# The last stage of a mixer and mixture-of-experts kernel, moved into the periods of the experts

## The diff under test

`finish` is gone. Expert 0 still accumulates by DMA. From expert 1 on, POOL reads the expert's rows of `acc` into SBUF (`share`), DVE adds the weighted result, and POOL writes the rows back; then the same rows are normalised, added to their rows of `x1` (`x1r`, gathered by indirect DMA) and written to the output by indirect DMA. Beside that, all 8192 rows pass once in 32 units of 256 rows, two or three in the period of each of experts 1 to 14: loaded by SP, statistics on DVE, seven small operations on POOL, normalised on ACT, added on POOL, stored by SP. A row of a unit that a later expert holds is written again by that expert. The bias is put into `yb` ahead, on ACT, and DVE's taking out of the banks multiplies with the gate in the same instruction.

```diff
-        x1_ring = ctx.enter_context(nc.sbuf_tensor("x1_ring", [P, RING, GT, D], F32))
         store = WeightStore(nc, ctx, fc1_weight, fc2_weight)
         choose(nc, c, fc1_bias, store)
-        experts(nc, c, store, fc2_bias, x1_ring)
-        finish(nc, c, of, x1_ring)
+        experts(nc, c, store, fc2_bias, of)
...
+        LATE = 1
+        SPAN = E - 1 - LATE
+        units = [(e, s) for e in range(LATE, E - 1)
+                 for s in range(UNITS * (e - LATE + 1) // SPAN - UNITS * (e - LATE) // SPAN)]
+        def late(e):
+            return LATE <= e < E
+        def unit_at(e, s):
+            return units.index((e, s)) if (e, s) in units else None
+        def loaded_in_slot(s, e):
+            return sum(unit_at(k, s) is not None for k in range(LATE, e + 1))
+        def acc_settled(eng, e):
+            if late(e):
+                eng.wait_ge(l_written, 16 * CT * (e - LATE + 1))
+            else:
+                need(eng, shared, 16 * CT * (e + 1))
...
+            def load_unit(e, s):
+                u = unit_at(e, s)
+                if u is not None:
+                    acc_settled(sp, e - 1)
+                    need(sp, u_out[s], 16 * loaded_in_slot(s, e - 1))
+                    sp.dma_start(u_ac[:, s], acc_u[u]).then_inc(u_in[s], 16)
+                    sp.dma_start(u_x[:, s], x1_u[u]).then_inc(u_in[s], 16)
...
+            def store_unit(e, s):
+                u = unit_at(e, s)
+                if u is not None:
+                    need(sp, u_summed, UT * (u + 1))
+                    need(sp, l_fixed, 16 * CT * (e - LATE))
+                    sp.dma_start(out_u[u], u_x[:, s]).then_inc(u_out[s], 16)
...
+            for e in range(E):
+                if e == 0:
+                    sp.dma_start(b2[:, 0], b2v[0]).then_inc(b2_in[0], 16)
+                    sp.dma_start(b2[:, 1], b2v[1]).then_inc(b2_in[1], 16)
+                quarter(e, 2)
+                store_unit(e - 1, 0)
+                store_unit(e - 1, 1)
+                quarter(e, 3)
+                load_unit(e, 0)
+                if not final(e):
+                    if e > 0:
+                        need(sp, y_read, CT * e)
+                        sp.dma_start(b2[:, (e + 1) % 2], b2v[e + 1]).then_inc(b2_in[(e + 1) % 2], 16)
+                    quarter(e + 1, 0)
+                store_unit(e - 1, 2)
+                if not final(e):
+                    load_unit(e, 1)
+                    quarter(e + 1, 1)
+                    load_unit(e, 2)
+            for s in range(3):
+                sp.wait_ge(u_out[s], 16 * loaded_in_slot(s, E - 1))
...
+            def norm_late(e, tiles):
+                act.wait_ge(l_scaled, e - LATE + 1)
+                for t in tiles:
+                    act.activation(yb[:, t], share[:, t, 0:D], ACT.Identity, bias=l_small[:, 4, t:t + 1],
+                                   scale=l_small[:, 3, t:t + 1]).then_inc(l_normed, 1)
+            def norm_unit(e, s):
+                u = unit_at(e, s)
+                if u is not None:
+                    act.wait_ge(u_scaled, u + 1)
+                    for t in range(UT):
+                        act.activation(u_ac[:, s, t, 0:D], u_ac[:, s, t, 0:D], ACT.Identity,
+                                       bias=u_small[:, s, 4, t:t + 1], scale=u_small[:, s, 3, t:t + 1]).then_inc(u_normed, 1)
...
+            def preset(e, j, tiles):
+                act.wait_ge(b2_in[j], 16 * (e // 2 + 1))
+                act.wait_ge(gate_ready, e + 1)
+                need(act, l_summed, CT * (e - LATE))
+                if e == LATE:
+                    act.wait_ge(share_ready, CT * LATE)
+                for t in tiles:
+                    act.activation(yb[:, t], b2[:, j], ACT.Copy, scale=gate[:, j, t:t + 1]).then_inc(l_preset, 1)
...
+                        if f == 5:
+                            norm_unit(e - 1, 2)
+                        if late(e - 1):
+                            if f == 6:
+                                norm_late(e - 1, (0, 1))
+                            if f == 7:
+                                norm_late(e - 1, (2, 3))
+                        if f == 14:
+                            norm_unit(e, 0)
+                        if f == 15:
+                            norm_unit(e, 1)
+                        if late(e) and not final(e):
+                            if f == 13:
+                                preset(e, j, (0, 1))
+                            if f == 15:
+                                preset(e, j, (2, 3))
...
-                need(dve, shared, 16 * CT * (e - 1), started)
+                if late(e - 3):
+                    dve.wait_ge(l_fixed, 16 * CT * (e - 2 - LATE))
+                else:
+                    need(dve, shared, 16 * CT * min(e - 2, LATE))
...
+            def weigh(e, j, t):
+                if not final(e):
+                    dve.wait_ge(l_preset, CT * (e - LATE) + t + 1)
+                dve.wait_ge(y_done, CT * e + t + 1)
+                to = share[:, t, 0:D] if final(e) else yb[:, t]
+                ins = dve.scalar_tensor_tensor(to, c.bank[t][:], gate[:, j, t:t + 1], to, ALU.mult, ALU.add)
+                ins.then_inc(y_read, 1)
+            def add_to_rows(e, j, t):
+                if t == 0:
+                    dve.wait_ge(l_in, 16 * CT * (e - LATE + 1))
+                    dve.wait_ge(y_read, CT * (e + 1))
+                    dve.tensor_tensor(share[:, :, D], share[:, :, D], gate[:, j], ALU.add)
+                dve.tensor_tensor(share[:, t, 0:D], share[:, t, 0:D], yb[:, t], ALU.add).then_inc(l_added, 1)
...
+            def stats_late(e, tiles):
+                if final(e):
+                    dve.wait_ge(y_read, CT * e + tiles[-1] + 1)
+                else:
+                    dve.wait_ge(l_added, CT * (e - LATE) + tiles[-1] + 1)
+                for t in tiles:
+                    dve.bn_stats(l_six[:, t], share[:, t, 0:D]).then_inc(l_six_done, 1)
...
+            def stats_unit(e, s):
+                u = unit_at(e, s)
+                if u is not None:
+                    dve.wait_ge(u_in[s], 32 * loaded_in_slot(s, e))
+                    for t in range(UT):
+                        ins = dve.bn_stats(u_six[:, s, t], u_ac[:, s, t, 0:D])
+                    ins.then_inc(u_six_done, 1)
+                    dve.wait_ge(u_six_done, u + 1)
+                    for t in range(UT):
+                        ins = dve.bn_aggr(u_mv[:, s, t], u_six[:, s, t])
+                    ins.then_inc(u_stats, 1)
...
-                    add_bias(e, j)
+                        if late(e - 1):
+                            if f == 0:
+                                for t in range(3):
+                                    add_to_rows(e - 1, 1 - j, t)
+                            if f == 1:
+                                add_to_rows(e - 1, 1 - j, 3)
+                            if f == 2:
+                                stats_late(e - 1, (0, 1))
+                            if f == 3:
+                                stats_late(e - 1, (2, 3))
+                            if f == 4:
+                                aggr_late(e - 1)
+                        if f == 4:
+                            stats_unit(e - 1, 2)
+                        if f == 9:
+                            stats_unit(e, 0)
+                        if f == 10:
+                            stats_unit(e, 1)
+                            if late(e):
+                                take_gates(e, j)
+                        if final(e) and f == 13:
+                            preset_rows(e, j, (0, 1))
+                        if final(e) and f == 14:
+                            preset_rows(e, j, (2, 3))
+                    if late(e):
+                        for t in range(CT):
+                            weigh(e, j, t)
+                    else:
+                        dve.wait_ge(b2_in[j], 16 * (i + 1))
+                        add_bias(e, j)
             for i in range(PAIRS):
...
+            def write_rows(e):
+                pool.wait_ge(l_added, CT * (e - LATE + 1))
+                for s in range(3):
+                    need(pool, u_in[s], 32 * loaded_in_slot(s, e))
                 for t in range(CT):
-                    at = bass.IndirectOffsetOnAxis(ap=idx[:, j, t:t + 1], axis=0)
-                    pool.indirect_dma_start(out=gp[:, j, t], out_offset=None, in_=c.probs.ap(), in_offset=at,
-                                            bounds_check=N - 1).then_inc(gp_in, 16)
+                    pool.indirect_dma_start(out=c.acc.ap(), out_offset=rows_of(e, t), in_=share[:, t], in_offset=None,
+                                            bounds_check=N - 1).then_inc(l_written, 16)
...
+            def scalars(gates, mv, sm):
+                own.then(pool.tensor_scalar(sm(0), gates, 1e-16, 1.0, ALU.max, ALU.mult))
+                own.then(pool.tensor_tensor(sm(1), sm(0), sm(0), ALU.mult))
+                own.then(pool.tensor_scalar(sm(2), sm(1), EPS, 1.0, ALU.mult, ALU.mult))
```

(118 more changed lines are left out.)

147 lines of the change are left out of this document (38 added, 109 removed).

## The program it belongs to

```python
x = x + _layernorm(_L0_attn_ref(_layernorm(x), ...))      # this x is "x1" in the kernel
xf = _layernorm(x).reshape(8192, 512)
...
probs = jax.nn.softmax(logits, axis=-1)
_, idx = jax.lax.top_k(logits.T, 512)                     # 16 experts, 512 tokens each
xe = xn[idx]
h = jax.nn.gelu(einsum('ecd,efd->ecf', xe, fc1_weight) + fc1_bias[:, None, :], approximate=False)
y = einsum('ecf,edf->ecd', h, fc2_weight) + fc2_bias[:, None, :]
gates = jnp.take_along_axis(probs.T, idx, axis=1)
output = zeros.at[flat_idx].add(y * gates)
gate_sums = zeros.at[flat_idx].add(gates)
output = where(gate_sums > 0, output / gate_sums, output)
x = x + _layernorm(output)                                # the last stage of the kernel
```

## Where the time went without the edit

| | us |
|---|---|
| median of 3 runs | 2581.47 (2579.47 to 2582.31) |
| profiled execution, its own time | 2579.99 |
| its span in the trace | 2578.2 |
| PE busy in the span | 2247.1 (87%) |
| DVE busy | 1691.1 (66%) |
| POOL busy | 1040.6 (40%) |
| ACT busy | 1004.1 (39%) |

### Its profile

One profiled execution on the slowest core, in us unless ns is written; L12 is line 12 of the kernel. 1 busy time (PEld: TensorE's weight loads), 2 busy tenths in 40 slices (PEclk: granted clock), 3 DMA queues, 4 the chain that ended last, 5 costly groups with the idle time before them and its releaser, 6 DMA issues. The chain is left out here.

```text
span 2578.2 us, 32024 instructions
## 1 busy us (share of the span) xinstructions
PE 2247.1 (87%) x10471; PEld 1789.9 (69%) x10471; DVE 1691.1 (66%) x3173; ACT 1004.1 (39%) x1673; POOL 1040.6 (40%) x1253
## 2 busy tenths in 40 slices
PE   7998999999999206999999999999999999999500
PEld 4487777777777104888888888888888888888400
DVE  6673656556555586767777677777677776766365
ACT  4553322322332102444444444444444444444143
POOL 5612554645545402442434254334424342531144
PEclk9999999999999656999999999999999999999755
DMA  8984334334322602777767667776777776678398
GB/s 286 312 282 170 136 140 151 135 130 157 132 96 83 106 2 54 119 136 124 125 119 127 116 113 129 126 118 119 136 123 122 122 127 117 115 128 171 81 338 322
DMA packets 389198, 370.34 MB, mean 144 GB/s; under 512 B 33936, under 2 KB 301216, under 8 KB 382912
## 3 DMA queue, kind: packets, MB, share of 16 engines
q1 hardware_dynamic: 358352, 315.83, 51.9%
q0 software_dynamic: 19264, 34.63, 7.5%
q10 hardware_dynamic: 11440, 18.10, 2.0%
HBM read 265.04 MB, written 103.43 MB: 143 GB/s over the span
## 5 line engine op out<-in xcount | busy, mean ns | idle before, releaser
L1369 PE MATMUL bank<-e_w,e_hr 128*128 128x512 f32 x3072 | 740.3, 391 | 1.5 <-DVE e_hr L1503 1.4
L1369 PE MATMUL bank<-e_xet,e_w 128*128 128x512 f32 x3072 | 738.2, 390 | 3.7 <-DVE e_xet L1534 3.7
L1369 PEld LDWEIGHTS bank<-e_xet,e_w 128*128 128x128 f32 x3072 | 578.6, 188 | 124.5 <-issue 4.1
L1369 PEld LDWEIGHTS bank<-e_w,e_hr 128*128 128x128 f32 x3072 | 573.9, 188 | 122.8 <-DVE e_hr L1503 3.9
L1647 POOL DMA_INDIRECT e_xe<-xn,e_idx_part x240 | 317.7, 1324 | 451.5 <-issue 411.0
L1449 ACT ACTIVATE e_h<-bank,b 128x512 f32<-128x512 f32 x256 | 176.5, 689 | 713.1 <-PE bank L1369 713.1
L1503 DVE TENSOR_TENSOR e_hr<-e_h,e_hr 128x512 fp32r<-128x512 f32 x256 | 175.3, 685 | 340.5 <-ACT e_hr L1451 340.5
L823 PE MATMUL bank<-m_xt,w_in 128*128 128x512 f32 x1536 | 372.6, 398 | 6.1 <-DVE m_xt L1006 6.1
L823 PEld LDWEIGHTS bank<-m_xt,w_in 128*128 128x128 f32 x1536 | 287.2, 189 | 73.9 <-DVE m_xt L1006 6.3
L1442 ACT CAST e_w<-e_w1t 128x512 fp32r<-128x512 f32 x256 | 158.4, 619 | 122.4 <-DVE e_w2t L1490 122.3
L823 PE MATMUL bank<-w_out,m_yr 128*128 128x512 f32 x768 | 189.4, 402 | 2.4 <-DVE m_yr L1062 2.2
(11 more groups left out here) (244 smaller groups left out, 2445.0 us busy)
## 6 DMA issues: line engine op xcount, KB each, us to landing
e_w1n<-in_L_ffn_fc_weight_dram SPq DMA_DIRECT2D x256, 256.0 KB, 7.1
e_w2n<-in_L_ffn_fc_weight_dram SPq DMA_DIRECT2D x256, 256.0 KB
raw<-decay SPq DMA_DIRECT2D x16, 1088.0 KB, 5.7
acc<-m_zero SPq DMA_DIRECT2D x16, 1056.0 KB, 5.3
f_ac<-acc SPq DMA_DIRECT2D x16, 1056.0 KB, 7.6
xg<-in_L_attn_x_dram SPq DMA_DIRECT2D x16, 1024.0 KB, 7.4
x_turned<-at_in SPq DMA_DIRECT2D x16, 1024.0 KB, 4.9
at_in<-x_turned SPq DMA_DIRECT2D x16, 1024.0 KB, 5.3
```

What stands on the lines that cost most here:

```text
L1369: ins = pe.matmul(bank, w, m, start=first_mm and n == 0, stop=last_mm and n == len(ops) - 1)
```

## On the chip

New time over old: 1.0054, so slower.

The changed kernel takes 2594.6 us (median, 2589.7 to 2610.2) against 2581.9 us before, in runs on the same chips: a ratio of 1.0054, with a 95% interval of 1.0036 to 1.0071. It is slower by half a per cent, where I had forecast 2515 us.

What follows compares the result with a forecast made beforehand. The prediction took PE to bound the expert periods, busy 92.00 us of 92.00. It summed 2581.5 - 135 + 65 = 2511.5 us, with something for contention about 2515 us, range 2462 to 2575 us.

Steps and rivals of the forecast that it cites:

- The gain: After the last expert: the 160 us stage with PE idle goes, about 25 us stay, so 135 us leave the path.
- The cost in the periods: Before each period's last GELU: ScalarE waits for POOL's scalars, about 5 us of idle PE in 13 periods, some 65 us.
- The other way out that it named: POOL and DMA both saturate, 13 periods grow by 11 us or more, end at 2590 us; slower had chance 0.11.
- DVE's room: In the expert periods: DVE gains about 8 us of work in 88 and has that room.
- The late unit: In the periods: unit loads queue behind 2 MB of weights and may stop DVE for a few us, partly hidden.
- the other delay: At the period's end: normalisations about 4 us late behind POOL's work, about 5 us of idle PE per period.
- The DMA engines: In the expert periods: the DMA engines' busy share goes from 0.74 to about 0.95.

## Afterwards

### Why the prediction was wrong

**The main cause of the measured outcome.** Moving the last stage took 136.7 us off the end and cost 149 us ahead of it, nearly all in the expert periods (163.6 of 166.9 us in the traced execution), because DVE, whose results PE needs in every step, was stopped by what was moved in. Two things stopped it: POOL's additions of tensors in SBUF, during which DVE's operations with two SBUF inputs stood still (up to 6.1 us for one of 0.7 us, 99 us longer than usual in all), and the load of each period's second unit, queued behind 2 MB of weights (DVE waited 109.9 us for it in 14 periods). PE idled 107.6 us more for it, and its matmuls took 56.0 us longer at a lower clock. With the additions moved to DVE and that load issued earlier, the same computation took 2486.6 us instead of 2594.6. Moving the additions also relieves POOL, and how much of the gain is due to that was not measured.

**The gain: right.** The prediction said that 135 us leave the path, since about 25 us stay behind the last expert of the 160 us there were. Measured: 24.1 us stay, 136.7 us leave.

**The cost in the periods: the step that failed.** The prediction put 65 us there, 5 us in each of 13 periods, and 149 us were measured, in the traced execution 12.2 us per period where the prediction had 5. It had the wrong mechanism too. It said that ACT would wait at the end of a period for seven small POOL operations queued behind POOL's indirect transfers, and hold up the last GELU. In the changed kernel ACT waits 13.1 us in all for them, and the last two steps of a period are as long as before (5.4 and 8.2 us). The wait is real, but the other two delays hid it, since they stop PE while POOL goes on: once both were taken away or made smaller (the second unit loaded ahead of the weights, and one-input operations in place of POOL's additions, x1 left out), ACT waited 61.9 us there and these steps grew by 3.4 us, some 44 us in 13 periods. And it was not bought off by order: in that kernel (2507.5 us), putting the small operations first made the operations and writes behind them late, and it took 31 us more (2538.5 us). So POOL's order of work leaves no slack there, as the prediction had feared.

**The other way out that it named: near in number, not in cause.** The prediction gave as the strongest way to the other side that POOL and the DMA engines both saturate, a period grows by 11 us or more and the kernel ends at 2590 us. The time came out 5 us from that, but POOL was busy 63 of 100 us and the DMA engines 0.80, so neither worked without a pause, and that the number is near is chance.

**DVE's room: wrong.** The prediction added up DVE's new work, 8 us in a period of 88, and concluded that it had the room; the price of DVE standing still was a term that it put at nothing, but for the few us of the late unit. The room is there: DVE did 5.9 us per period more still in the fastest of the kernels. But a sum of busy time doesn't tell when DVE is stopped. It took POOL's additions for work of POOL alone, at 0.7 to 1.1 us each; they took 1.3 us and were time that DVE lost as well, wherever it had an operation with both inputs in SBUF to do. In the changed kernel a DVE subtraction that starts at 2171.63 us ends at 2177.57, just behind the four POOL additions of 2172.02 to 2177.01 us; by the recorded starts it had begun 0.39 us ahead of them and stood still all the same. DVE's taking out of the PSUM banks, one input of which isn't in SBUF, ran at its usual speed beside such additions (0.74 us at most). The Trainium skill, "SBUF — State Buffer", section "SBUF: two separate sides", states that the two engines share a pair of SBUF ports under an "exclusive lock, not a bandwidth split", which a DVE operation with two SBUF inputs takes against a GpSimd operation that reads SBUF, and that the other one blocks. The trace agrees, with one thing beside it: in this row DVE did not come in between the four additions, while with one-input operations and a semaphore between them the two engines took turns, at 1.09 us for DVE's 0.68.

Replacing the additions by one-input operations (0.70 us each, `x1` left out) saved 49 us, and the time by which DVE's instructions were stretched fell from 99 to 26 us. Doing these operations twice, so that POOL was busy with them longer than with the additions (192 us against 156), gave 46 us back, with DVE stretched by 49 us. So both forms hold DVE, the two-input addition about twice as much for its time, and the kernel's time doesn't follow the stretch alone. Of the 3.4 us per period by which the two one-input kernels differ, 1.1 us lie in the last two steps, where ACT waits for POOL's longer chain, and 2.3 us in the step where PE waits for DVE's copy of the token list; how this divides between causes was not measured.

**The late unit: named, but given away.** The prediction said that the unit loads queue behind 2 MB of weights and may stop DVE for a few us, in part hidden in the other delay. It was 8 us in each period, and it was the other delay that hid. DVE could stand a wait at that place before: it waited there 4.7 us per period for the gathered tokens, and all of PE's waits for `e_hr` were 1.4 us. In a period where the wait was 8.3 us PE idled 4.8 us and its next twelve matmuls took 5.12 us instead of 2.88. Alone, the earlier load gave back only 13 us, as the additions' hold and the wait for the small operations moved into the steps behind; together with the one-input operations 87 us came back.

**The clock: left out.** PE's busy time from the first to the last expert rose by 56.0 us for the same matmuls, a third of what this stretch lost. The mean granted clock there was 1.00 before and 0.96 after. In the period from 2096 to 2197 us PE's idle stretches of 2.0 and 4.8 us were each followed by matmuls at the lower level of 1.2 GHz (twelve in 4.6 and 5.1 us instead of 2.9; the granted clock was 0.50 from 2111 to 2114 us and from 2169 to 2175.6 us), and one of 1.6 us was not (3.0 us). An idle stretch of 2.03 us that ended at 1299.78 us was followed by twelve matmuls in 2.9 us. The prediction counted only the idle time itself.

**The DMA engines: too high, and no cause.** It expected a share of 0.95; it was 0.80, and the kernel with 2486.6 us moves the same 417.0 MB.

**What stays open.** The fastest kernel still has periods of 91.8 us against 88.6; 2.1 us of that lie in the steps around DVE's wait for the gathered tokens and 1.0 us in the step of the list copy. Why was not tried. Nor does a run move the additions to DVE while the unit still loads late, or keep POOL's chain as long with DVE left alone.

### What to carry to other kernels

When work moves under a bound engine, follow the engine that feeds it step by step: for every new wait, and every operation of another engine that can make it stand still, ask how late the feed may come in that very step, and count PE's slower restart on top of the idle time. Additions of large SBUF tiles on POOL are not free for DVE; here DVE did them itself in half the time and the kernel gained 95 us, with POOL's chain shortened as well. Delays in one period hide each other, so removing one of several tells little: the late load alone gave 13 us, with the other repair the pair gave 87.

### What the runs showed of the hardware

- A DVE subtraction of 128x512 fp32 with both inputs in SBUF takes 0.68 us; beside four POOL additions in a row one took 5.94 us. DVE's transposes (0.71 us at most in the whole run) and its operations with a PSUM input (0.74 us at most beside POOL's additions) were not stretched. A DVE copy of 128x4 with one input was: one took 4.42 us beside such additions, 0.14 us in the median.
- POOL's one-input operation of 128x512 takes 0.62 us undisturbed and 0.93 to 1.05 us when it takes turns with DVE, its two-input addition 1.3 us on average; the same addition on DVE takes 0.68 us.
- After 4.79 us without work PE ran twelve matmuls in 5.12 us instead of 2.88 us. In the expert periods 107.6 us of added idle time came with 56.0 us of added busy time.
- Plain indirect writes of 128 rows of 2 KB kept POOL for 1.05 us each on average into `acc` and 1.2 us into the output, where those with an accumulate operation took it 1.64 us.
